# Moving two kinds of cast and the context sum to GpSimd, and dropping the maximum ahead of the softmax

## What was changed

The two casts from int8 move from ScalarE to GpSimd. The copy and the additions into `ctx_s` move from VectorE to GpSimd. The maximum of k over the heads, which was subtracted from k, is no longer computed; k gets its bias alone, with one tensor_scalar for each of the 16 chunks.

```diff
@@ prologue_unit
-            c1 = P.op("scalar", lambda e, p8=p8, pbf=pbf: e.activation(pbf, p8, AF.Copy),
+            c1 = P.op("gpsimd", lambda e, p8=p8, pbf=pbf: e.tensor_copy(pbf, p8),
                       deps=[dl] + sl_pbf[slot].wdeps())
@@ att_pre
-            tprev = None
-            for step, chi in enumerate(range(1, CH)):
-                src1 = kmx[:, :] if step > 0 else k_sb[:, 0:TA]
-                tprev = P.op("vector", lambda e, chi=chi, s1=src1: e.tensor_tensor(
-                    kmx[:, :], s1, k_sb[:, chi * TA:(chi + 1) * TA], ALU.max),
-                    deps=sl_k.rdeps() + ((sl_kmx.wdeps() + sl_zt1.wdeps()) if step == 0 else []))
-                sl_k.read(tprev)
...
             tkp = None
             for chi in range(CH):
                 kv = k_sb[:, chi * TA:(chi + 1) * TA]
-                tkp = P.op("vector", lambda e, kv=kv, c=chi: e.scalar_tensor_tensor(
-                    kv, kv, bk_c[:, c:c + 1], kmx[:, :], ALU.add, ALU.subtract),
-                    deps=[tkm] + sl_k.wdeps() + init_small)
-                sl_kmx.read(tkp)
-            sl_zt1.read(tkp)
+                tkp = P.op("vector", lambda e, kv=kv, c=chi: e.tensor_scalar(
+                    kv, kv, bk_c[:, c:c + 1], None, ALU.add),
+                    deps=(sl_k.wdeps() + sl_k.rdeps() + init_small) if chi == 0 else [])
@@ att_pair_back
                 if i == 0 and h == 0:
-                    tc = P.op("vector", lambda e, ev=ev: e.tensor_copy(ctx_s[:], ev),
+                    tc = P.op("gpsimd", lambda e, ev=ev: e.tensor_copy(ctx_s[:], ev),
                               deps=[tt_] + sl_ctx.wdeps())
                 else:
-                    tc = P.op("vector", lambda e, ev=ev: e.tensor_tensor(ctx_s[:], ctx_s[:], ev, ALU.add),
+                    tc = P.op("gpsimd", lambda e, ev=ev: e.tensor_tensor(ctx_s[:], ctx_s[:], ev, ALU.add),
                               deps=[tt_])
@@ ffnA_load
-            tc = P.op("scalar", lambda e, s=slot: e.copy(wgubf_v[s], wgu8_v[s]),
+            tc = P.op("gpsimd", lambda e, s=slot: e.tensor_copy(wgubf_v[s], wgu8_v[s]),
                       deps=[dl] + sl_wgubf[slot].wdeps() + extra_dep)
```

## The program it belongs to

```python
xn = layernorm(x)                                # x: 4 x 4096 x 2048
# attention inside each token: 32 heads of 64
qkv = einsum('nlck,cki->nlci', xc, Wqkv) + bqkv
scores = einsum('nlcd,nled->nldce', q, k) / 8    # products of single elements
attn = softmax(scores, axis=-1)
ctx = einsum('nldcm,nlcd->nldm', attn, v)
s = ctx.transpose(0, 1, 3, 2) @ Wout + bout
# feed-forward, weights int8, 2048 -> 8192 -> 2048
f = silu(xn @ w_gate * s_gate) * (xn @ w_up * s_up)
g = silu(f @ w_down * s_down)
return x + s * g
```

## The kernel as it stood

| | us |
|---|---|
| time, median of 2 runs | 6115.0 (6110.4 to 6119.6) |
| profiled execution: its time | 5931.0 |
| profiled execution: its span, slowest core | 5929.4 |
| VectorE (DVE) busy | 4370.7, 74% |
| TensorE (PE) busy | 3402.7, 57% |
| ScalarE (ACT) busy | 2108.6, 36% |
| GpSimd (POOL) busy | 173.0, 3% |
| DVE busy from 1200 to 4200 us, of 3000 | 2763.4 |
| DVE, maximum over k at L450, both forms | 50.5 + 3.6 |
| DVE share of the chain that ended last | 65% |

### Profiler output for the unedited kernel

The page is one execution under the profiler, slowest core; times in us unless marked ns, Lnnn a source line. Parts: engine busy times, 40 slices in busy tenths (PEclk is TensorE's granted clock), DMA queues, the critical chain, the costliest instruction groups (busy, mean ns, idle before and its releaser), DMA issues.

```text
span 5929.4 us, 41607 instructions; the slowest of 8 cores (5911.1 to 5929.4 us)
## 1 busy us (share of the span) xinstructions
PE 3402.7 (57%) x13325; PEld 1339.4 (23%) x13584; DVE 4370.7 (74%) x7799; ACT 2108.6 (36%) x1729; POOL 173.0 (3%) x324
## 2 busy tenths in 40 slices
PE   2456455454636464645454554545364649797978
PEld 0012222121212121212121221212121214343433
DVE  2659899999999999989899999999899941111111
ACT  2324444444444444444444444444444410000000
POOL 0000000000000000000000000000000000000000
PEclk8678677676768677767776777767676879898989
DMA  2110101011010101010101010010101036666776
GB/s 76 61 38 10 45 19 36 23 32 35 20 41 14 46 9 46 8 47 9 46 9 45 13 43 23 32 33 22 38 16 41 13 108 187 200 186 197 187 196 167
DMA packets 196810, 358.38 MB, mean 60 GB/s; under 512 B 51568, under 2 KB 109040, under 8 KB 196592
## 3 DMA queue, kind: packets, MB, share of 16 engines
q1 hardware_dynamic: 126960, 263.40, 15.6%
q0 software_dynamic: 17408, 50.35, 2.4%
q10 hardware_dynamic: 52224, 41.96, 2.2%
HBM read 263.36 MB, written 92.27 MB: 60 GB/s over the span
## 4 chain that ended last, share of the span: by engine, by line
DVE 65%; PE 18%; ACT 6%; DMA 6%; issue 4%; SPq 1%; ACTq 1%; DVEq 0%; POOLq 0%; POOL 0%
PE pb L724 15%; DVE ctx_s L581 9%; DVE E_s L569 9%; DVE E_s L500 9%; DVE zt L517 5%; DVE Zall L540 4%; DVE zt L520 3%; DVE abf L665 3%; DMA s_d<-s_stage 3%; DVE zt L561 3%; DVE zt L558 3%; DVE zt L522 2%; ACT E_s L506 2%; DVE zt L490 2%; DVE zt L487 2%
## 5 line engine op out<-in xcount | busy, mean ns | idle before, releaser
L637 PE MATMUL pb<-xn,abf 128*128 128x512 bf16 x3919 | 1670.4, 426 | 986.6 <-ACT abf L654 982.6
L641 PE MATMUL pb<-xn,abf 128*128 128x512 bf16 x4096 | 1735.3, 424 | 451.8 <-ACT abf L620 332.7
L506 ACT ACTIVATE E_s<-E_s 128x4096 bf16<-128x4096 bf16 x256 | 925.9, 3617 | 2186.2 <-DVE E_s L500 2172.9
L724 PE MATMUL pb<-xn,abf 128*128 128x512 bf16 x4014 | 930.2, 382 | 166.1 <-DMA abf<-wdbf_d 140.4
L637 PEld LDWEIGHTS pb<-xn,abf 128*128 128x128 bf16 x4096 | 437.0, 107 | 1994.9 <-issue 1599.4
L581 DVE TENSOR_TENSOR ctx_s<-ctx_s,E_s 128x2048 bf16<-128x2048 bf16 x496 | 607.6, 1225 | 17.0
L743 DVE SCALAR_TENSOR_TENSOR abf<-abf 128x512 bf16<-128x512 bf16 x64 | 44.3, 693 | 778.3 <-ACT abf L738 778.3
L641 PEld LDWEIGHTS pb<-xn,abf 128*128 128x128 bf16 x4096 | 436.7, 107 | 771.9 <-issue 200.7
L569 DVE TENSOR_TENSOR E_s<-zt,E_s 128x4096 bf16<-128x4096 bf16 x256 | 586.8, 2292 | 8.8
L500 DVE TENSOR_TENSOR E_s<-zt,k_sb 128x4096 bf16<-128x4096 bf16 x256 | 586.7, 2292 | 8.9
L724 PEld LDWEIGHTS pb<-xn,abf 128*128 128x128 bf16 x4096 | 382.3, 98 | 713.7 <-issue 187.2
(11 more groups left out here) (61 smaller groups left out, 2403.4 us busy)
## 6 DMA issues: line engine op xcount, KB each, us to landing
abf<-wdbf_d SPq DMA_DIRECT2D x256, 512.0 KB, 4.7
wdbf_d<-pstbf ACTq DMA_DIRECT2D x128, 256.0 KB, 3.0
ai<-wgu_pk SPq DMA_DIRECT2D x64, 512.0 KB, 4.6
fuse_d<-abf POOLq DMA_DIRECT2D x256, 128.0 KB, 2.0
xn<-fuse_d SPq DMA_DIRECT2D x16, 2048.0 KB, 18.9
af<-x_fm SPq DMA_DIRECT2D x4, 4096.0 KB, 16.8
pst<-wd_pk SPq DMA_DIRECT2D x128, 128.0 KB, 2.8
af<-x_fm SPq DMA_DIRECT2D x64, 256.0 KB, 4.9
```

Source lines behind the costliest of these rows:

```text
L506: tX = P.op("scalar", lambda e, ev=ev2: e.activation(ev, ev, AF.Exp), deps=[tE])
L637: mmg = P.op("tensor", lambda e, w=w_g, rv=rv, f=(chi == 0), l=(chi == CH - 1), b=gbank: e.matmul(pb[b][:, 0:TT], w, rv, start=f, stop=l), ...
L641: mmu = P.op("tensor", lambda e, w=w_u, rv=rv, f=(chi == 0), l=(chi == CH - 1), b=ubank: e.matmul(pb[b][:, 0:TT], w, rv, start=f, stop=l), ...
L724: mmt = P.op("tensor", lambda e, w=w, rv=rv, f=(m == 0), l=(m == M - 1), b=bank: e.matmul(pb[b][:, 0:TT], w, rv, start=f, stop=l), deps=de ...
```

## Expected

The prediction took VectorE to bound stage A; 6115 - 720 (work off VectorE) + 2250 (GpSimd additions) + 100 (evictions waiting for casts) = 7745 us. It predicted 7740 us, range 7150 to 8350, with chance 0.95 for slower by over 2%.

## Timing with the edit

New time over old: 1.248, so slower.

The changed kernel takes 7460.3 us (median of 11 runs, 7382.2 to 7571.6) against 6110.8 us (median of 10, 5927.5 to 6121.8). The ratio of the comparable runs is 1.248, with a 95% interval of 1.242 to 1.255.

What follows compares the result with a forecast made beforehand.

Steps and rivals of the forecast that it cites:

- VectorE bounds the first stage: Stage A: VectorE is busy for 2763 of 3000 us from 1200 to 4200 us, and the chain runs through it.
- The change takes 720 us off VectorE: Stage A: additions (608 us), copies (about 11), maximum over k (54 and about 20), part of k's bias leave VectorE: some 720 us.
- The third of the 90 us for k's bias: k's bias, L464 before: perhaps a third of its 90 us leaves VectorE, counted within the 720 us.
- The additions stay on the path: Each pair: next products L500 write E_s slots the additions read, so VectorE waits for both GpSimd halves; 2250 us.
- will stand still: Before products L500: VectorE, working in order, waits while GpSimd adds both halves.
- the cause that was priced: Wait of the next products for E_s slots that GpSimd's additions still read: 512 x 4.4 = 2250 us.
- One addition on GpSimd takes 4.4 us: Sum into ctx_s: 2048 columns assumed at 4.4 us, an estimate between 2.8 and 5.5 us.
- The casts mostly fit between two pairs, and cost 100 us at the tiles' starts: Casts (231 us on ScalarE) mostly fit GpSimd's time between pairs; q, k, v evictions wait 6 us a tile, 100 us total.
- The sum: -720 + 2250 + 100 = 1630 us more: Whole kernel: work off VectorE, GpSimd's additions and the evictions' wait, added to 6115 us, give 7745 us.
- counts in full: Sum into ctx_s: each of 512 GpSimd operations adds its whole time; break-even only under 1.4 us each.
- The way to end not slower: GpSimd adds at VectorE's pace of 1.2 us: about 6030 us; chances 0.03 faster by over 2%, 0.02 within 2%.

## Review

### Why the prediction was right in its time and wrong in its mechanism

The main cause: while GpSimd runs an addition or a cast, the VectorE instruction that comes next (in these traces a bias operation, a product or a sum) does not get through until it is done. So the work that was moved off VectorE still takes VectorE's time, at GpSimd's pace. VectorE's untouched instructions grew by 2057 us (the two bias operations alone from 256 to 1835 us) against 682 us of work taken away. When 480 GpSimd additions with no connection to any other work were put into the kernel before, it rose from 5929 to 7647 us.

- VectorE bounds the first stage. Right: it is on 75% of the chain after the change (65% before), and the time follows its busy and held time.
- The change takes 720 us off VectorE. Nearly right: 682 us. The third of the 90 us for k's bias, counted as saved, did not arrive: adding the bias alone takes 91.5 us. The form is cheaper, 65.0 us where GpSimd does memsets and no casts, but in the changed kernel casts hold it, and VectorE waits longer for the k evictions.
- The additions stay on the path because the next products write the slots of `E_s` that the additions read, and VectorE "will stand still". This is the step that failed. VectorE does lose the time, but not in that wait: with a third pair of slots, so that no product waits for an addition, the kernel took 7368 to 7385 us, as with two (7370 to 7381), and in the changed kernel VectorE idles for 26.9 us ahead of those products. It loses the time inside its bias operations, 1919 and 1665 ns long instead of 250. The slot wait was real, but hidden: with GpSimd doing memsets and the bias operations in a form that memsets do not hold, VectorE idled for 1268 us ahead of the products and the kernel took 6650 us; a third pair of slots brought it to 5664. So two causes cover the same stretch of each pair of heads. The hold alone was enough, as the third pair of slots shows; that the slots alone would have been is shown with memsets, and inferred for the additions. The time came out in the range partly by luck: the cause that was priced was not the one at work. A reader who had acted on the prediction would have added slots and gained nothing.
- One addition on GpSimd takes 4.4 us. Nearly right: 4.05 us (median), 4.14 on average, so 512 operations took 2086 us and not 2250. The Trainium skill, GPSIMD Engine Reference, section Performance versus the Vector engine, states 4497 ns for 2048 columns of fp32; in bf16 this trace has 4052 ns. Its ratio of 1.96 to VectorE, from 2293 ns there, is of fp32 too; here it is 4052 to 1225 ns, or 3.3.
- The casts mostly fit between two pairs, and cost 100 us at the tiles' starts. Wrong by the same cause: with the casts back on ScalarE the kernel took 7016 us instead of 7381, and with only the casts moved (and the maximum dropped) it took 6135 us instead of 5930. In the changed kernel they hold VectorE for 235 us more, mostly in the bias operations and the products, and leave it idle for 130 us more, where ScalarE's evictions come late; moved alone they lengthen VectorE's busy time by 244 us, mostly in the tree of sums. GpSimd had room for them; VectorE had none.
- The sum: -720 + 2250 + 100 = 1630 us more was predicted, and 1452 us were measured between the profiled executions. The sum on GpSimd with the maximum dropped brings 7016 - 5929 = 1087 us of it, the casts the other 365. Two terms were off in opposite ways: for the sum on GpSimd, less the work taken off VectorE, -720 + 2250 = 1530 us had been predicted, 443 too many, and for the casts 100, 265 too few. That each addition "counts in full" is not so either: with the 682 us of work that left, the sum cost the kernel 1769 us, 85% of its 2086 us on GpSimd.
- The way to end not slower was an addition at VectorE's own pace, 1.2 us. The traces show 4.05 us. As long as GpSimd's instructions hold VectorE's, even an addition of that pace would gain little; no run has one.

What the traces show fits the Trainium skill, SBUF — State Buffer, section Who interferes with whom: VectorE and GpSimd share a pair of ports into the on-chip memory, the instruction that comes second waits until the first is done, and it contends if the VectorE instruction has two SBUF inputs and GpSimd's reads, or if the VectorE instruction is in a mode that takes both ports. The runs agree with both halves: VectorE's additions with two inputs went from 1225 to 3031 ns beside GpSimd additions, and stayed at 1225 beside GpSimd memsets; the one-input bias operations went from 250 to 1118 and 916 ns beside the memsets. That the bias operations and the tree's copies are in such a mode is the page's account; the runs show only that they are held.

### What to carry to other kernels

Moving elementwise work from a VectorE that sets the time to an idle GpSimd gained nothing here, because the two hold each other: price the moved work at GpSimd's pace and put it on VectorE's path, whether or not a wait connects them. ScalarE, 36% busy before this change, ran the same casts in the same time (3605 ns against 3660), and VectorE beside them lost nothing: of the tree's sums of 128 x 512 before the change, 31 ran beside such a cast, and none of all 512 took more than 427 ns, against 735 on average with the casts on GpSimd. Its exponentials took 3617 ns in every trace. In the profile, look for instructions that the diff does not touch and whose mean length has grown; idle time and waits show next to nothing of it (27 us ahead of the products here), and such a hold can hide a second wait behind it.

### What the runs showed of the hardware that was not expected

- The hold appears as length of the VectorE instruction and not as idle time: 64 x 128 elements took up to 4.11 us instead of 0.25, and ended with GpSimd's instruction.
- It depends on the form: a bias operation of 64 x 128 with one SBUF input takes 250 ns alone and 916 to 1604 on average in the kernels with memsets, up to 3.54 us beside a memset of 3.53 us; as scalar_tensor_tensor with two inputs it takes 348 ns beside memsets too. Beside GpSimd additions forms with two inputs are held as well (a scalar_tensor_tensor of 128 x 512: 692 to 2004 ns on average).
- GpSimd's times for 128 partitions in bf16: addition of 2048 columns 4.05 us, copy of 2048 columns 1.89 us, memset of 4096 columns 3.53 us, cast of 4096 columns from int8 3.60 us.
- GpSimd is held in turn: its addition took 4920 ns on average instead of 4144 where an addition of VectorE was running at its start.
